# One load of x in place of four at the start of a transformer layer

## What was changed

SyncE issues one transfer of 1 MB for x, whose runs in memory are the whole 8 KB of a partition, in place of four transfers of 256 KB with runs of 2 KB. The first weights, which were issued between the second and the third transfer of x, now come behind all of x. One semaphore takes the place of four, and VectorE waits for it once, ahead of the first tile's statistics.

```diff
-        s_x = [sem(f"x_loaded{i}") for i in range(4)]
+        s_x = sem("x_loaded")
...
         def _(sp):
-            sp.dma_start(xin[:, 0:2, :], x[:, 0:2, :]).then_inc(s_x[0], 16)
-            sp.dma_start(xin[:, 2:4, :], x[:, 2:4, :]).then_inc(s_x[1], 16)
+            sp.dma_start(xin[:, :, :], x).then_inc(s_x, 16)
             sp.dma_start(w_raw[:, 0, :], w[0, 0]).then_inc(s_first[0], 16)
-            sp.dma_start(xin[:, 4:6, :], x[:, 4:6, :]).then_inc(s_x[2], 16)
-            sp.dma_start(xin[:, 6:8, :], x[:, 6:8, :]).then_inc(s_x[3], 16)
             sp.dma_start(prob[:, 0:KT * INTER], up_w).then_inc(s_upraw, 16)
...
             def x_statistics(t):
-                dve.wait_ge(s_x[t // 2], 16)
+                if t == 0:
+                    dve.wait_ge(s_x, 16)
                 statistics(xin[:, t, :], t)
```

## What the kernel has to compute

```python
def _layernorm(x, axis=-1, eps=1e-05):
    m = jnp.mean(x, axis=axis, keepdims=True)
    v = jnp.var(x, axis=axis, keepdims=True)
    return (x - m) / jnp.sqrt(v + eps)

xn = _layernorm(x, axis=-1)
x = x + _L0_attn_ref(xn, Wq, Wk, Wv, Wo) + _L0_ffn_ref(xn, gate_w, up_w, down_w, expert_weight, ln_gamma, ln_beta)
```

## The kernel as it stood

| what | value |
|---|---|
| time, median of 3 runs | 309.05 us (308.81 to 309.29) |
| profiled execution, slowest core (core 4), first to last instruction | 308.2 us |
| spans of the cores 0 to 7 in that execution | 307.2, 304.7, 304.8, 306.4, 308.2, 304.7, 306.4, 304.1 us |
| busy on core 4 | TensorE 292.6 us (95%), VectorE 269.9 (88%), ScalarE 172.2 (56%), GpSimd 159.9 (52%) |
| share of the load of x in the chain that ended last | 3% |

### Profiler output for the unedited kernel

The page is one execution under the profiler, slowest core; times in us unless marked ns, Lnnn a source line. Parts: engine busy times, 40 slices in busy tenths (PEclk is TensorE's granted clock), DMA queues, the critical chain, the costliest instruction groups (busy, mean ns, idle before and its releaser), DMA issues.

```text
span 308.2 us, 5518 instructions; the slowest of 8 cores (304.1 to 308.2 us)
## 1 busy us (share of the span) xinstructions
PE 292.6 (95%) x1812; PEld 263.1 (85%) x1812; DVE 269.9 (88%) x590; ACT 172.2 (56%) x356; POOL 159.9 (52%) x178
## 2 busy tenths in 40 slices
PE   8279999999999989999899999999999999999995
PEld 8148999998897979897789888989898989898994
DVE  0777965668969999999999999999999999999684
ACT  1157554735646647474566656666666666667641
POOL 1384772586181676809882885644554451442030
PEclk9957999999999999999999999999999999999999
DMA  5971011055566161625463456263624352426201
GB/s 81 350 233 70 1 36 34 1 136 139 132 141 163 36 172 55 163 68 130 111 148 93 123 117 170 69 140 100 177 67 120 87 152 55 107 63 154 53 3 68
DMA packets 39276, 33.28 MB, mean 108 GB/s; under 512 B 4560, under 2 KB 35664, under 8 KB 38992
## 3 DMA queue, kind: packets, MB, share of 16 engines
q1 hardware_dynamic: 37008, 25.58, 31.6%
q0 software_dynamic: 2240, 7.34, 9.5%
HBM read 12.72 MB, written 0.52 MB: 43 GB/s over the span
## 4 chain that ended last, share of the span: by engine, by line
PE 70%; DVE 10%; POOL 8%; DMA 4%; SPq 4%; issue 3%; ACT 1%; DVEq 0%; POOLq 0%
PE ps L467 67%; SPq L360 3%; DMA xin_or_acc_y<-x 3%; DVE blocks_or_relu L817 2%; POOL w_hi L389 2%; POOL w_lo L400 2%; PE ps L595 2%; DVE up_or_pT L826 2%; DVE xin_or_acc_y L749 1%; DMA down_or_moved<-blocks_or_relu 1%; DVE ps L804 1%; DVE xin_or_acc_y L847 1%; POOL w_raw L397 1%; POOL xin_or_acc_y L453 1%; DVE stats L722 1%
## 5 line engine op out<-in xcount | busy, mean ns | idle before, releaser
L680 ACT ACTIVATE prob_or_up_raw<-ps,neg_max 128x256 f32<-128x256 f32 (+1 forms) x64 | 50.7, 792 | 41.3 <-DVE neg_max L804 41.0
L389 POOL TENSOR_TENSOR w_hi<-w_raw,mask 128x512 fp32r<-128x512 f32 x29 | 40.6, 1401 | 32.4 <-PE ps L467 32.2
L804 DVE CUSTOM_DVE_ANT_0 ps<-ps,mask 128x256 f32<-128x256 f32 (+1 forms) x64 | 52.3, 818 | 1.1 <-PE ps L467 1.0
L400 POOL TENSOR_TENSOR w_lo<-w_raw,w_hi 128x512 fp32r<-128x512 f32 x32 | 45.0, 1405 | 12.2 <-ACT w_hi L616 9.9
L467 PE MATMUL ps<-xT_lo,w_hi 128*128 128x512 f32 x96 | 38.3, 399 | 0.7 <-DVE xT_lo L757 0.7
L467 PE MATMUL ps<-xT_hi,w_hi 128*128 128x512 f32 x96 | 38.4, 400 | 0.0
L467 PE MATMUL ps<-xT_hi,w_lo 128*128 128x512 f32 x96 | 38.3, 399 | 0.0
L467 PE MATMUL ps<-w_lo,xT_hi 128*128 128x256 f32 x128 | 37.4, 292 | 0.0
L616 ACT ACTIVATE qk_hi<-ps 128x512 fp32r<-128x512 f32 x48 | 28.7, 597 | 15.5 <-PE ps L467 14.0
L467 PE MATMUL ps<-w_hi,xT_lo 128*128 128x256 f32 x128 | 36.3, 283 | 0.0
L467 PE MATMUL ps<-w_hi,xT_hi 128*128 128x256 f32 x128 | 36.0, 282 | 0.0
(11 more groups left out here) (103 smaller groups left out, 693.9 us busy)
## 6 DMA issues: line engine op xcount, KB each, us to landing
xq_eg_or_moved<-blocks_or_down_raw SPq DMA_DIRECT2D x128, 80.0 KB, 2.5
down_or_moved<-blocks_or_relu SPq DMA_DIRECT2D x112, 80.0 KB, 2.1
w_raw<-w POOLq DMA_DIRECT2D x28, 256.0 KB, 3.3
xin_or_acc_y<-x SPq DMA_DIRECT2D x4, 256.0 KB, 8.4
w_raw<-w SPq DMA_DIRECT2D x4, 256.0 KB, 12.2
prob_or_up_raw<-up_w SPq DMA_DIRECT2D x1, 1024.0 KB, 11.9
blocks_or_down_raw<-down_w SPq DMA_DIRECT2D x1, 1024.0 KB, 13.7
xin_or_acc_y<-x_own SPq DMA_DIRECT2D x1, 512.0 KB, 3.3
```

Of the source, the lines that this page charges most:

```text
L389: link(pool.tensor_tensor(w_hi[:, part, :], w_raw[:, part, :], mask[:, 0:512], ALU.add))
L400: return pool.tensor_tensor(dst, raw, high.bitcast(F32), ALU.subtract)
L680: act.activation(prob_at(i), sc_cols(i), ACT.Exp, bias=neg_max[:, at:at + 1], scale=-1.0, accum_out=prob_sum[:, at:at + 1]).then_inc(s_exp, 1)
L804: dve.tensor_tensor_reduce(out=sc_cols(i), in0=sc_cols(i), in1=mask[:, S - 2 * P * (i + 1):S], scale=1.0, scalar=MASKED, op0=ALU.add, op1= ...
```

## Expected

The first load was taken to bound the slowest core's start: x landing at 8.9 us, plus 6.24, starts normalisation 0.5 us later, about half perhaps won back by longer runs and fewer issues; 309.3 us predicted, range 307.0 to 311.2.

## Timing with the edit

New time over old: 0.9979, so close to no change.

The changed kernel is faster by a little: 308.88 us median against 309.50, each of 20 runs, ratio 0.9979 with a 95% interval from 0.9969 to 0.9989. On 309.5 us that ratio is -0.65 us, with -0.96 to -0.34 as the interval. The ratio, and all that follows, leaves out executions in a slower state with a lower granted clock, as two of the 20 before (323.85 and 339.22 us). The forecast was 309.3 us and a start that comes later, so the direction was missed.

A forecast was written before the change was run, and what follows sets the result against it.

The forecast's parts named there:

- What bounds the start: Start of the slowest core: only the first load bounds it; normalisation starts at 14.67 us, and a late start is not made up.
- The sum behind the landing: VectorE's chain from x landing at T: four statistics, then 5.31 us less 0.57 us of waiting; normalisation starts at T + 6.24.
- T = 8.9: Landing of the whole of x on the slowest core, from the old transfer rates; moves the start by +0.5 us.
- half of a loss of 0.5 us: At the first load: longer runs and fewer issues may shorten the slow stretch, worth about half the later start.
- the slow stretch: The 3 us before 6.75 us on the slowest core: 0.19 MB moved at 64 GB/s, DMA engines 90% busy.
- the break-even of 8.43 us: Slowest core: the landing time T of the whole of x at which normalisation starts as early as before.
- The strongest way to the other side: First load: 2 KB runs cause the slow stretch; at 360 GB/s x needs 2.9 us, T about 5, kernel 305.6 us.
- Core 7 has slack: Core 7 breaks even at a landing of about 6.0 us, but its span is 304.1 us against 308.2.

## Looking back

### Why the prediction was wrong

The main cause of the outcome: one transfer, issued first and alone, brings the whole of x in at 7.06 us on the mean of the cores, where the four old transfers with the weights among them bring it in at 10.22 us, and these 3.2 us pay for the wait for all of x and a little more. With the old transfers and the new wait alone the kernel was 1.0% slower than before (interval 0.6% to 1.4%; about a fifth of that arises at its end, see the last section); with the new transfer as well it was 0.21% faster (0.11% to 0.31%).

Where the 3.2 us come from, step by step from the old transfers to the new one (means over the cores, one execution each):

- Longer runs: 0.6 us. With four transfers of 8 KB runs in the place of the old ones, the weights still among them, x landed at 9.62 us in place of 10.22; the ranges over the cores overlap, so this step is not clear. Two transfers with runs of 4 KB landed 0.8 us earlier than two with 2 KB (8.01 and 8.80), and so did 2 KB runs that lie side by side in DRAM (8.02), so part of it may be where the runs lie.
- Taking the 256 KB of first weights from among the parts of x to behind them: 1.2 us. With that changed as well, x landed at 8.42 us. The other way round, with the weights put ahead of the one transfer, x landed at 8.43 us in place of 7.06, and the gain in time was gone (ratio 0.9997).
- One issue in place of four: 1.4 us, from 8.42 to 7.06 us. The last of the four is issued at 2.63 us, the one at 0.73. The four take every fourth partition each, which was not tested apart. The Trainium skill, "DMA: Bandwidth & Descriptors", section "Measured (HBM→SBUF, 128 partitions, SWDGE, issued from GpSimd)", says "Batch DMAs to ≥1 MiB for ≥75% of peak"; one transfer of 1 MiB against four of a quarter, issued here from SyncE, agrees in direction, and no run here shows the 75%.

Why packets are held up at all is not shown: between 1 and 7 us the packets of x took 84 ns (2 KB, before) and 309 ns (8 KB, after) at the median, but up to 1.9 and 2.0 us at worst.

Point by point:

- What bounds the start was right in the main. The prediction had the normalisation hang on the first load and on nothing else. In every variant that waits for the whole of x it followed the landing, by 5.2 to 6.3 us; the 1.1 us between these two is a second thing that bounds it, GpSimd's work on the first weights (last section).
- The sum behind the landing was right to 0.01 us: it said that the normalisation starts 6.24 us after the whole of x has landed, and core 4 started at 13.71 us, 6.23 us after 7.48. That is luck in part. The sum holds a term that the prediction had not read out of its rows, a collision of VectorE with GpSimd of about 1 us (last section). It fell into the chain in both kernels on core 4, at different operations. On the other cores the distance was 5.88 to 6.26 us, and in variants where the collision fell away it was 5.18.
- The step that failed is the landing. The prediction took it from the old transfer rates, "with x alone in front and the same rates, T = 8.9", and allowed for half of a loss of 0.5 us to be won back. On core 4 it was 7.48, and 6.24 to 7.60 on all. The rate in the slow stretch was taken as a fact of that time of the kernel, and it was a product of the old transfers: between 3.75 and 6.75 us core 4 moved 64 GB/s before and 281 after. With the old transfers and the new wait alone that stretch was slow again, at 63 GB/s on core 4. So the forecast put the landing behind the break-even of 8.43 us, and it came 0.95 us ahead of it. That the forecast time still lies only 0.4 us from the measured one is luck: the landing on core 4 was wrong by 1.4 us, and what was won there did not all reach the end.
- The strongest way to the other side, that the slow stretch comes from the 2 KB runs and falls away with them, a landing at 5 us and a kernel of 305.6, had the right direction and was too bold. With the old order and runs of 8 KB, core 4 moved 213 GB/s in that stretch, and with two transfers of 2 KB runs ahead of the weights 258, so in these runs the 64 GB/s came only where 2 KB runs and the old order met. Packets were still held up in the new kernel: 8 KB took 0.46 us on the mean against 0.31 at the median.
- "Core 7 has slack" was right. Its normalisation started 1.40 us later than before, its span grew from 304.1 to 305.6, and it did not set the end.

Why the core that was watched gained 0.96 us at the start, and the kernel only 0.65: the time is that of the slowest of eight cores. The latest start moved from 14.76 to 13.71, 1.05 us, but the mean only from 13.49 to 13.20, since cores whose second quarter of x came early before (6.40 and 6.69 us) now wait for all of it. Over the 48 cores of the six profiled kernels whose last store looks alike (the last section tells what sets the other four apart), a straight line gives span = 292.7 + 1.00 x start, with a scatter of 0.84 us and a standard error of 0.14 on the factor: a start is passed on about in full, but in three of the six kernels the core that starts last is not the one that ends last. So a gain of the latest core counts for less than its size; the measured 0.65 us (0.34 to 0.96) lies between the gain of the mean, 0.29, and that of the latest, 1.05.

Part of the scatter is the tensor engine's clock. The stretch from 26 to 29 us on core 4, before and then after (the third number from the end is the granted clock):

```profile
26.00:29.00 3.00, 3.00 (x21) 3.00 (x21) 1.17 (x2) 2.88 (x4) 1.19 (x1) 0.73 0.49 175
```

```profile
26.00:29.00 3.00, 3.00 (x17) 3.00 (x16) 1.46 (x1) 2.83 (x6) 2.18 (x1) 0.54 0.34 124
```

Both start this stretch at the lower level, 1.2 GHz, and rise to 2.4 in it, before at 27.6 us and after at 28.8, although the first product started 0.96 us earlier after. The dummy transposes, the engine's last work before the fall, ended at 9.28 us before and at 8.16 after. So core 4 gave back part of what it had won. Whether the change causes this is open: the end of the transposes differs from core to core by 0.9 to 1.5 us in every kernel.

### What to carry to other kernels

Ask when the last byte that the first dependent step needs lands, and issue that as one transfer, ahead of everything else: here the order and the number of issues moved the landing by 1.2 to 1.4 us each, the length of the runs by less. A rate read from a trace belongs to the transfers that were in flight, so it is a poor forecast for others; the wait can be priced by itself, with the old loads, before the load is changed. On a chip where the slowest of eight cores counts, read the start on all cores: here, what evened them out was worth less than the gain of the latest core, and more than that of the mean.

### What the hardware showed that was not expected

A VectorE operation of 0.17 us waits out a GpSimd operation. Core 4 of the changed kernel, GpSimd (POOL) and VectorE:

```profile
9.28 1.26 POOL L397 TENSOR_TENSOR w_lo<-w_raw,w_hi 128x512 fp32r<-128x512 f32 x1 [7.12 <-ACT w_hi L613]
9.34 1.22 DVE L313 TENSOR_SCALAR shifted_variance<-moments 128x4 f32<-128x4 f32 x1
```

Both end within 0.02 us of each other (10.54 and 10.56). With the first weights ahead of x, their split on GpSimd was over before the chain began, the same line took 0.17 us, and the normalisation followed the landing by 5.18 us on all cores in place of 5.9 to 6.3. The Trainium skill, "SBUF — State Buffer", section "SBUF: two separate sides", calls the port pair that the two engines share "an exclusive lock, not a bandwidth split"; the trace agrees. In the kernel before, the same work of GpSimd met another operation of the chain on core 4, and this is what the prediction's sum carried unseen:

```profile
11.51 1.26 POOL L400 TENSOR_TENSOR w_lo<-w_raw,w_hi 128x512 fp32r<-128x512 f32 x1 [9.36 <-ACT w_hi L616]
11.76 1.03 DVE L317 TENSOR_TENSOR tmp<-rstd,negated_half_of_it 128x4 f32<-128x4 f32 x1
```

So weights that come in behind x cost up to 1.1 us on the chain, and those ahead of it cost 1.37 us of landing.

The last store can end late because of something that is no data. In the kernels with four semaphores and one wait (among them the one with the old loads), the last instruction came 3.1 to 3.6 us behind the last VectorE operation on the mean of the cores, against 2.5 to 2.6 in the others. The last store of core 4, before and then with four transfers of every fourth partition and the weights among them (what, queue, KB each, median us to landing):

```profile
out<-xin_or_acc_y SPq DMA_DIRECT2D x2, 256.0 KB, 2.1
```

```profile
out<-xin_or_acc_y SPq DMA_DIRECT2D x2, 256.0 KB, 2.8
```

On core 4 of the second, the records of single packets have an 8 KB packet of the instruction queue from 306.42 to 307.50 us on the heels of the last data, and the 4 bytes that report the store only at 307.50; before, that packet came 1.9 us after the report. On six of the eight cores that packet took only 0.31 us, less than the 1.1 us by which they too ended later, so it is not the whole account. These kernels have a few instructions more, and it fits that this moves the fetch; that was not tested. Whatever the cause, 0.6 to 1.1 us of the loss of those four kernels lies at their end and not at the load, which is why landings and starts, and not times, carry the comparison above.
